# Three engines' loops written out, two waits reordered and a coefficient copy removed in a one-core graph network layer

### What is the reference?

```python
h = jnp.maximum(_layernorm(x, axis=-1), 0.0)          # x: 100000 nodes x 64
m = h @ weight[0]
ew = edge_attr[:, 3:4]                                 # 25000 edges, dst sorted
ea = (edge_attr[:, :3] @ W_e + b_e) * ew
e = concatenate([m[dst] * ew, m[src] * ew, ea], -1) @ W_pre + b_pre
# per destination node: mean, min, max and std of e over its edges
agg = concatenate([mean, mn, mx, std], -1)
amp = log(deg + 1.0) / avg_log; att = avg_log / log(deg + 1.0)
o = concatenate([m, agg, agg * amp, agg * amp * att], -1) @ W_post + b_post
gi = o @ W_ih.T + b_ih; gh = h @ W_hh.T + b_hh         # each split into r, z, n
r = sigmoid(i_r + h_r); z = sigmoid(i_z + h_z)
n = tanh(i_n + r * h_n)
return x + (1.0 - z) * n + z * h
```

### What was edited?

The loops of VectorE, ScalarE and TensorE become Python loops, so that every step is in the instruction stream and every semaphore value is a constant. VectorE no longer copies the block's coefficients into COEF; their two readers take slices of COEFS. In `input_n` the wait for the T just made stands behind the two other waits. In `scan` the sums of a half wait for the sums of the half before (a new semaphore, `sums_scanned`), and the wait for the extremes stands ahead of the extremes alone.

```diff
-PER_STEP = 15
+PER_STEP = 14
-            def coefficients(b):
-                at = b.times(TILES)
-                at = at if isinstance(at, int) else dve.snap(at)
-                making("coef", ts(COEF[b.par][:, :, :], COEFS[:, bass.ds(at, TILES), :], 1.0, None, ALU.mult))
             def weights(b):
-                after("coef", "rstd")
+                after("rstd")
                 rs = RSTD[:, E0:E1].rearrange("p (t w) -> p t w", w=2)
-                making("rw", tt(RW[:, :, :], rs, spread(COEF[b.par][:, :, 1], 2), ALU.mult))
+                making("rw", tt(RW[:, :, :], rs, spread(COEFS[:, TILES * b.off:TILES * b.off + TILES, 1], 2), ALU.mult))
...
             def input_n(i, c):
-                after("t")
                 dve.wait_ge(q["gates_done"], i.times(4 * CHUNKS, 4 * c + 3))
                 wait(dve, q["tanh_d"], i.times(CHUNKS, c - 1))
+                after("t")
                 tt(U[c % 2][:, :], T[:, :], GATE[:, 3, :], ALU.add).then_inc(q["t_u"], 1)
...
             def scan(i, h):
-                wait(dve, q["scan_done"], i.times(2, h))
+                wait(dve, q["sums_scanned"], i.times(2, h))
                 wait(dve, q["o_done"], i.next(-1).times(1))
...
-                dve.tensor_tensor_scan(S[:, cols], KEEP_B[:, cols], H[:, cols], s0, ALU.mult, ALU.add)
+                dve.tensor_tensor_scan(S[:, cols], KEEP_B[:, cols], H[:, cols], s0, ALU.mult, ALU.add)\
+                    .then_inc(q["sums_scanned"], 1)
+                wait(dve, q["scan_done"], i.times(2, h))
                 dve.tensor_tensor_scan(MX[i.par][:, cols], CAP_B[:, cols], EP[:, cols], m0, ALU.min, ALU.max)\
                     .then_inc(q["scan_done"], 1)
...
             def post_scaled(b, tiles=TILES):
-                making("t1", tt(T1[:, 0:tiles, :], EPT[:, 0:tiles, C:P], spread(COEF[b.par][:, 0:tiles, 0], C), ALU.mult))
+                making("t1", tt(T1[:, 0:tiles, :], EPT[:, 0:tiles, C:P], spread(COEFS[:, TILES * b.off:TILES * b.off + tiles, 0], C), ALU.mult))
...
-                    coefficients(n)
                     row_stats(n, 3)
...
-            for k in range(2, 4):
-                base[0] = At(None, k)
-                step(base[0])
-            with dve.Fori(0, (BLOCKS - 9) // SLOTS) as j:
-                for k in range(SLOTS):
-                    base[0] = At(j, 4 + k, SLOTS)
-                    step(base[0])
-            for k in range(BLOCKS - 5, BLOCKS - 1):
+            for k in range(2, BLOCKS - 1):
                 base[0] = At(None, k)
                 step(base[0])
...
-            with act.Fori(0, (BLOCKS - 5) // 2) as j:        # and the same for pe
-                step(At(j, 2))
-                step(At(j, 3))
-            step(At(None, BLOCKS - 3))
-            step(At(None, BLOCKS - 2))
+            for k in range(2, BLOCKS - 1):
+                step(At(None, k))
```

More of the change, by code:

```diff
@@ L179, in gnn_kernel @@
         HO = [sb(f"HO{i}", [P, TILES, 2 * C]) for i in range(2)]
-        COEF = [sb(f"COEF{i}", [P, TILES, 2]) for i in range(2)]
         VTS = sb("VTS", [P, EB])
@@ L267, in gnn_kernel @@
             shift_ready xn_scaled norm_done h_kept parked_rows
-            vt_done vt_copied qk_done qk_evac scan_done means_ready squares_ready v_ready std_ready
+            vt_done vt_copied qk_done qk_evac sums_scanned scan_done means_ready squares_ready v_ready std_ready
             o_done od_done t3_done t3_copied g_done sig_g gru_u tanh_g res_done
@@ L899, in _ @@
             dve.sem_inc(q["tables_ready"], 1)
-            coefficients(b0)
             weights(b0)
```

### Where does the old version spend its time?

One profiled execution on the slowest core, in us unless ns is written; L12 is line 12 of the kernel. 1 busy time (PEld: TensorE's weight loads), 2 busy tenths in 40 slices (PEclk: granted clock), 3 DMA queues, 4 the chain that ended last, 5 costly groups with the idle time before them and its releaser, 6 DMA issues. The chain is left out here.

```text
span 980.3 us, 14520 instructions
## 1 busy us (share of the span) xinstructions
PE 818.5 (84%) x3801; PEld 503.0 (51%) x3801; DVE 867.2 (88%) x1771; ACT 774.5 (79%) x1602; POOL 630.9 (64%) x604
## 2 busy tenths in 40 slices
PE   1177889999999988999988999988999999999961
PEld 0033555555655645555645555645555655655550
DVE  4869799999999989999989999989999999999861
ACT  1178689889889879889879889879889889889940
POOL 5777046767767775767765767765767777771234
PEclk9999899999999999999999999999999999999996
DMA  4343332533434433433433433433433444352221
GB/s 133 76 140 130 116 115 75 182 123 111 155 121 128 140 122 105 162 121 128 143 123 105 162 121 128 143 123 106 162 122 128 143 137 149 110 180 89 72 86 36
DMA packets 45884, 121.33 MB, mean 124 GB/s; under 512 B 14738, under 2 KB 17752, under 8 KB 39694
## 3 DMA queue, kind: packets, MB, share of 16 engines
q1 hardware_dynamic: 27022, 102.82, 30.1%
q0 software_dynamic: 18816, 18.07, 7.7%
HBM read 82.23 MB, written 39.85 MB: 125 GB/s over the span
## 5 line engine op out<-in xcount | busy, mean ns | idle before, releaser
L440 POOL DMA_INDIRECT XG<-in_x,GIDX x392 | 403.6, 1030 | 218.7 <-issue 111.7
L1171 PE MATMUL GATE<-HT,DW 128*128 128x512 f32 x784 | 373.8, 613 | 40.6 <-ACT HT L953 35.2
L445 POOL DMA_INDIRECT out<-RES,FIRST_SIDX x196 | 223.1, 1138 | 112.5 <-issue 59.2
L953 ACT ACTIVATE XN<-X,SHIFT,RSTD 128x64 f32<-128x64 f32 x784 | 269.9, 432 | 0.6
L1171 PEld LDWEIGHTS GATE<-HT,DW 128*128 128x128 f32 x784 | 137.9, 193 | 202.2 <-issue 99.5
L953 ACT ACTIVATE NN<-U,DB 128x512 f32<-128x512 f32 x98 | 70.8, 722 | 91.2 <-DVE U L601 90.7
L1232 PE MATMUL EP<-SW,HOT 128*128 128x256 f32 x392 | 101.1, 380 | 0.0
L546 DVE BATCH_NORM_STATS2 STATS<-X 128x6 f32<-128x128 f32 x392 | 85.8, 284 | 10.3 <-DMA X<-in_x 10.3
L592 DVE SCALAR_TENSOR_TENSOR T<-GATE,DB,SR 128x512 f32<-128x512 f32 x98 | 73.0, 745 | 21.2 <-ACT SR L953 14.6
L1232 PEld LDWEIGHTS EP<-SW,HOT 128*128 128x128 f32 x392 | 75.3, 192 | 13.8 <-issue 0.2
L1213 PE MATMUL EP<-ROWP,MST 128*128 128x128 f32 x392 | 77.3, 279 | 5.2 <-DVE MX L645 3.8
(11 more groups left out here) (170 smaller groups left out, 1340.7 us busy)
## 6 DMA issues: line engine op xcount, KB each, us to landing
SEG<-seg_rows SPq DMA_DIRECT2D x25, 1536.0 KB, 6.7
X<-in_x SPq DMA_DIRECT2D x24, 1024.0 KB
out<-OUT SPq DMA_DIRECT2D x24, 1024.0 KB, 5.2
parked<-RES SPq DMA_DIRECT2D x25, 256.0 KB
XG<-in_x,GIDX POOLq DMA_INDIRECT x392
out<-RES,FIRST_SIDX POOLq DMA_INDIRECT x196, 2.2
ATT<-attr_rows SPq DMA_DIRECT2D x75, 30.0 KB
attr_rows<-X SPq DMA_DIRECT2D x1, 750.0 KB
```

Of the source, the lines that this page charges most:

```text
L440: pool.indirect_dma_start(XG[b.slot][:, t, w, :], None, x, bass.IndirectOffsetOnAxis(GIDX[:, at:at + 1], 0)).then_inc(gathered[b.slot], 16)
L445: pool.indirect_dma_start(out, bass.IndirectOffsetOnAxis(index[:, at + t:at + t + 1], 0), results[:, t, :], None, bounds_check=bound, oob_ ...
L953: return act.activation(out_, in_, func, **kw)
L1171: mm(GATE[:, g, :], DW[:, g, :], HT[c % 2][:, :], start=True, stop=True).then_inc(q["gates_done"], 1)
```

### What were the times without the change?

| | |
|---|---|
| time, median of 3 runs | 983.67 us (981.91 to 984.31) |
| the profiled execution: its own time / span in the profile | 981.95 us / 980.3 us |
| VectorE (DVE) busy | 867.2 us, 88% of the span, 1771 instructions |
| TensorE (PE) busy | 818.5 us, 84% |
| ScalarE (ACT) busy | 774.5 us, 79% |
| GpSimd (POOL) busy | 630.9 us, 64% |
| DMA | 121.33 MB, mean 124 GB/s |

### What was expected?

VectorE was taken to bound the steady steps; 983.67 us less 16.8 us for loops and 10 us for waits and copy gave about 957 us, stated as 956 because steps after the loop could lose small waits fully; range 946 to 968 us.

### What happened to the run time?

The kernel now needs 1.8% less time.

The changed kernel takes 966.12 us (median of 4 runs, 965.22 to 967.29), beside 983.58 us for the kernel before: the ratio is 0.9823, with a 95% interval of 0.9808 to 0.9838. That is 17.5 us saved. The time lies inside the predicted range of 946 to 968 us, 10 us above the forecast of 956 us.

What follows compares the result with a forecast made beforehand.

Steps and rivals of the forecast that it cites:

- VectorE bounds the steady steps: Steady steps of about 36 us: VectorE instructions follow one another with few idle gaps, mostly from loops and waits for its own results.
- the loops cost 16.8 us: Steps 4 to 20 on VectorE: 584.33 us looped against 567.5 us for sixteen steps of 35.47 us, about 16.8 us saved.
- the step that leaves the loop: VectorE's step from 756.88 to 792.35 us, 35.47 us long, against 36.52 us a step from step 4 to 20.
- 2.25 us stall: VectorE at the pass boundary: 2.25 us of idle time with nothing to wait for; the steps behind it are longer too.
- the shorter scans, the earlier U and the missing copy bring 10 us more: VectorE's second sum scan 4.6 us, U behind T 5.5 us, coefficient copy 1.9 us; together 12 us, counted as 10.
- only 2 of 12 us: Part of the 12 us from waits and copy was to come back as waits for ScalarE, so 10 was counted.
- U gains 0.12 us when the wait for T stands last: U directly behind T, twice a step: the late wait last gives 0.12 us back, 46 times, 5.5 us.
- The 0.19 us gap: On VectorE, twice a step, U follows T directly and sits idle 0.19 us; 0.12 us of it was to return.
- long streams might leave engines short of instructions: Strongest way to slower: 2.25 us stalls in 16 VectorE steps add 36 us, about 993 us; slower by over 0.3% had 0.04.

### Why was the prediction right in direction and range, and where it missed?

The main cause of the measured 17.5 us is VectorE's loop. With that loop alone written out, and nothing else of the change, the kernel took 963.87 us beside 982.04 us, 18.2 us less. With the loops of ScalarE and TensorE alone written out it took 979.74 us, 2.3 us less. With all three loops alone it took 960.26 us, 21.8 us less. The rest of the change gave 4 to 5 us of that back.

- That VectorE bounds the steady steps and that the loops' cost lies on its path: right for the kernel before. In the sixteen steps that it used to loop over, the kernel before and the one with only the loops written out have the same VectorE busy time (545.99 and 545.92 us), and the steps take 584.33 and 563.33 us. With every step written out it is no longer VectorE alone: with scans and copy changed too, and the old wait order kept, its busy time in these steps fell by another 3.4 us, and they took 563.26 us all the same.
- That the loops cost 16.8 us: right in mechanism, too small. The forecast took the step that leaves the loop, 35.47 us, as the undisturbed one; VectorE itself ran most of it in its loop, and ScalarE and TensorE were looping too. The next step, with VectorE's written out, took 35.28 us, and a step in which no engine loops takes 35.21 us, so the term was 21.0 us in the sixteen steps.
- What the boundary of a pass costs was only named, with its 2.25 us stall. It costs more: behind the stall TensorE stood idle for 3.39 us, its granted clock averaged 0.72 over the next 6 us, eight gate matmuls took 5.40 us where they take 3.70 us at 2.4 GHz, and VectorE then waited 1.49 us for ScalarE. With two of the three boundaries taken away (two passes of eight steps in place of four of four) the kernel took 976.06 us, 6 us less than before. No run here tells what fills the stall. The Trainium skill (Advanced Engine Details and Errata, Control Flow Timing) puts a compare-and-branch at about 108 ns; the stall seen here is about twenty times that, so by this estimate the branch itself is a small part of it.
- What looping costs inside a step was not told apart from the boundaries. With two passes the sixteen steps still took 9.8 us more than with VectorE's loop alone written out (575.04 and 565.27 us), and the one boundary left made its step 2.2 us longer. The other 7.6 us lie in looped steps. U's waits for T are the likely place, 7.6 us in all in the kernel before and none with VectorE's loop written out, but no run separates them from the rest of the loop.
- That the shorter scans, the earlier U and the missing copy bring 10 us more: this step failed. With the order of the waits ahead of U put back and the rest of the change kept, the kernel took 961.05 us, the same as with the loops alone, so scans and copy bring nothing that can be measured. The scans did get shorter, by 0.31 us a step up to the instruction behind them, but VectorE's next T then waited 0.39 us for ScalarE: T starts 5.78 us after the first scan either way. The forecast had allowed for such waits, but only 2 of 12 us.
- That U gains 0.12 us when the wait for T stands last: wrong in sign. In written-out steps U starts 0.78 us behind T with the wait for T first, 0.84 us with it in the middle and 0.88 us with it last. Twice a step this lengthens the step from 35.20 to 35.41 us and costs the kernel 4 to 5 us (961.05 to 966.12 us; twenty steps of 0.21 us are 4.2 us). The 0.19 us gap that the forecast meant to close was one of the looped steps; it had already gone in the written-out ones.
- That long streams might leave engines short of instructions: nothing of that size happened. Between 200 and 900 us no idle time of VectorE is put down to "issue" in the changed kernel. One U, at 448.43 us, started 0.36 us later than the others; with the wait for T in the middle the same U came as late, and there the profile says "issue". One instruction queue moved more, 31 packets and 0.51 MB in place of 8 and 0.13 MB, which is 16 KB a packet. The Trainium skill (Advanced Engine Details and Errata, ISA Cache) gives an instruction cache line of 16 KB, 256 instructions; the packet size in the trace agrees with it.

The forecast of 956 us was 10 us too low because it added 10 us for waits and copy where the kernel lost 5, and this was partly offset by a loop term that was 4 to 5 us too small. That the time still fell inside 946 to 968 us is in part luck: with the loops at the forecast 16.8 us and the rest as measured it would have been about 971 us, outside.

### What carries over to other kernels?

Measure an undisturbed step where no engine loops, and compare the looped steps with it: the cost of a loop is the stall at the boundary, what the stall does to other engines, and what the looped steps in between lose. Before counting a gap of the busiest engine as gain, find the wait that ends next behind it; a gap closed ahead of a cross-engine wait only makes that wait longer. Try a wait order instead of arguing it: here the late semaphore was cheapest when waited for first.

### What did the runs show of the hardware?

- A fulfilled wait ahead of a late one was not free on VectorE: about 0.05 us for each (0.78, 0.84 and 0.88 us from T to U with none, one and two ahead of it, all steps written out). The Trainium skill (VectorE: DVE Perf Modes, The DRAIN you can't avoid) found a semaphore after every operation to cost nothing extra in a chain of copies. The case here is another one, three waits ahead of one instruction, and no run here repeats that chain.
- TensorE's clock did not answer to idle time alone. In the kernel before, after 3.39 us of idle time, eight gate matmuls took 5.40 us; with two passes of eight steps, after 3.15 us, they took 3.70 us. In the profiled execution of the changed kernel they took 5.40 us in the last step after only 1.88 us of idle time, at a granted clock of 0.50 between 918 and 920 us; with the loops alone written out they took 3.70 us there after 1.78 us. A difference of 1.7 us between two kernels can be this alone.
